# Packed bias for all layer-0 scores, with the next pair's maxima and shift half a head pair earlier

### What is the reference?

```python
attn = einsum('bqd,bkd->bqk', q, k) / sqrt(64)
attn = attn + rel_bias_h[..., :, None] + rel_bias_w[..., None, :]   # 32 + 32 values for each query
attn = softmax(attn, axis=-1)
out = einsum('bqk,bkd->bqd', attn, v)
```

### What was edited?

All layer-0 scores use four products, so both halves' packed tiles hold both column blocks: `packed0` doubles to the size of `packed1`, and its packing goes from 12 to 16 transfers. The first eight maxima of the second pair are made in the value projection, the others half a pair ahead. The shift for pair p+1 moves from unit 13 to unit 9 of pair p, between the value products of units 5 and 6; the low half of the bias is rounded behind the maxima of unit 10. Buffers and the order of SyncE's queue follow: `packed0` takes the place of weight slot 1, one bias set moves to weight slot 4, and the steps that finish the previous pair's output (normalise, out_hi, out_lo, invert) move to other units.

```diff
-PACKED_FROM = ([6, 12], [4, 10])
-BEFORE = [1, 1, 0] + [1] * 9 + [0, 0, 1, 1]
-BEFORE_FIRST = [1] * 13 + [0, 1, 1]
-BEHIND = [u in (1, 5, 9) for u in range(2 * QT)]
+BEFORE = [1] * 9 + [0] + [1] * 6
+BEFORE_FIRST = [1] * 8 + [0, 0] + [1] * 6
+BEHIND = [u == 1 for u in range(2 * QT)]
+IN_V = 8
+SHIFT_AT = 9
...
+V_AHEAD = [107 + 9 * (n // 2) for n in range(IN_V)]
...
-    return (192, 256)[h] * (p + 1)
+    return 256 * (p + 1)
...
-    packed = [m.put("packed0", [128, 2, HALF], F32R, at=slot_at[0]),
+    packed = [m.put("packed0", [128, 2, 2, HALF], F32R, at=slot_at[1]),
...
# SyncE
+            load_bias(1)
             for c in range(QK_CHUNKS, QK_CHUNKS + V_CHUNKS):
                 weights(0, c)
-            load_bias(1)
+            pack(0, 0)
             load_bias(2)
-            pack(0, 0)
-            pack(0, 1)
             for p in range(PAIRS):
-                if 0 < p < PAIRS - 2:
-                    load_bias(p + 2)
...
+                pack(p, 1)
+                if p:
+                    spread(0, p - 1, 1)
+                if p + 3 < PAIRS:
+                    load_bias(p + 3)
...
                 if p < LAST:
                     pack(p + 1, 0)
+                spread(0, p, 0)
...
# ScalarE
+                    if u == 8 and p < LAST:
+                        widen(p + 1)
+                    if u == SHIFT_AT and p < LAST:
+                        bias_hi(p + 1)
...
-                    if u == (11 if p else 12) and p < LAST:
-                        widen(p + 1)
-                    if u == (12 if p else 13) and p < LAST:
-                        bias_hi(p + 1)
...
# VectorE
-                    if p < LAST and u == 13:
+                    if p < LAST and u == SHIFT_AT:
                         shift(0, p + 1)
+                    if p < LAST and u == SHIFT_AT + 1:
                         bias_lo(p + 1)
...
-                    if u == (11 if p else 12):
+                    if p and u == 11:
+                        normalise(0, p - 1, 1)
+                    if u == 12:
                         invert(0, p, 0)
...
# TensorE
-                is_packed = f == 0 and u >= PACKED_FROM[p > 0][half] and (half == 1 or t >= QT // 2)
-                parts = 4 if f or is_packed else 5
+                parts = 4
...
-                    if is_packed and u in PACKED_FROM[p > 0] and k == 3:
+                    if f == 0 and u % QT == 0 and k == 3:
                         pe.wait_ge(pack_in[half], packed_no(p, half))
...
-                    if u == 13 and 0 < p < LAST:
-                        shift(0, p + 1)
                     if u % GROUPED == 1 and u > 1:
                         for e in range(u - GROUPED - 1, u - 1):
-                            if e == 10 and p == 0:
+                            if e == SHIFT_AT - 3 and p < LAST:
                                 shift(0, p + 1)
                             values(0, p, e)
```

More of the change, by code:

```diff
@@ L129, in max_at @@
     return k, 0, *key_span(k)
-BEFORE = [1, 1, 0] + [1] * 9 + [0, 0, 1, 1]
-BEFORE_FIRST = [1] * 13 + [0, 1, 1]
-BEHIND = [u in (1, 5, 9) for u in range(2 * QT)]
+BEFORE = [1] * 9 + [0] + [1] * 6
[3 more added lines that the diff above has]
+SHIFT_AT = 9
 def maxima_until(p, u):
-    n = 0
+    n = IN_V
     for q in range(p + 1):
@@ L143, in maxima_until @@
         for e in range(u + 1 if q == p else 2 * QT):
-            n += before[e] + BEHIND[e]
+            n += before[e] + (BEHIND[e] if q else 0)
     return min(n, LAST * 2 * QT)
 def maxima_around(p, u):
-    first = maxima_until(p, u - 1) if u else maxima_until(p - 1, 2 * QT - 1) if p else 0
+    first = maxima_until(p, u - 1) if u else maxima_until(p - 1, 2 * QT - 1) if p else IN_V
     n = min(first + (BEFORE if p else BEFORE_FIRST)[u], LAST * 2 * QT)
@@ L163 @@
 V_GROUPS = tuple(n * CT for n in VN)
-SLOTS = ([0, 1] * (CHUNKS // 2 - 1) + [0, 4], [0, 2, 3] + [1, 0, 2] * 3)
+SLOTS = ([0, 1] * 4 + [0, 0, 1, 4], [0, 2, 3] + [1, 0, 2] * 3)
 EVERY_CHUNK = [(f, c) for f in range(LAYERS) for c in range(CHUNKS)]
@@ L357, in build @@
         m.at += 12 * KB if s < 2 else 0
+    bias_at = [m.at + 12 * KB, one + 40 * KB, one + 36 * KB, m.at]
     slot_at.append(m.at)
@@ L361, in build @@
     w_lo.append(m.put("w_lo4", [128, CT, CHUNK], F32R, at=m.at + 6 * KB))
-    m.at += 12 * KB
-    bias_at = [m.at, one + 40 * KB, one + 36 * KB, slot_at[1]]
-    m.at += 8 * KB
+    m.at += 20 * KB
     b_hi, b_lo, b_hi_raw, b_lo_raw = [], [], [], []
@@ L600, in load_bias @@
                 s = SET_OF[0][p]
[L601 to L604, removed]
+                if p > 2:
+                    sp.wait_ge(pack_in[0], packed_no(p - 3, 0))
                     sp.wait_ge(pack_in[1], packed_no(p - 3, 1))
@@ L625, in pack @@
                 else:
-                    sp.wait_ge(v_mm, v_until(0))
+                    sp.wait_ge(v_mm, (2 * QT, v_until(0))[h])
                 cols = slice(h * HALF, (h + 1) * HALF)
@@ L633, in pack @@
                             rows = part[a + BLOCK * n:a + BLOCK * n + BLOCK, cols].bitcast(F32)
-                            if h:
-                                rows = rows.unsqueeze(1).to_broadcast([BLOCK, 2, HALF])
+                            rows = rows.unsqueeze(1).to_broadcast([BLOCK, 2, HALF])
                             sp.dma_start(to[b:b + BLOCK, n], rows).then_inc(pack_in[h], 16)
-                        for c in range(1 + h):
+                        for c in range(2):
                             at = a + SIDE + BLOCK * c
                             columns = part[at:at + BLOCK, cols].bitcast(F32)
-                            dst = to[b + SIDE:b + SIDE + BLOCK, :, c, :] if h else to[b + SIDE:b + SIDE + BLOCK]
-                            sp.dma_start(dst, columns.unsqueeze(1).to_broadcast([BLOCK, 2, HALF]))\
+                            sp.dma_start(to[b + SIDE:b + SIDE + BLOCK, :, c, :], columns.unsqueeze(1).to_broadcast([BLOCK, 2, HALF]))\
                                 .then_inc(pack_in[h], 16)
@@ L681, in _ @@
             send_g(5)
+            load_bias(1)
             for c in range(QK_CHUNKS, QK_CHUNKS + V_CHUNKS):
                 weights(0, c)
-            load_bias(1)
+            pack(0, 0)
             load_bias(2)
-            pack(0, 0)
-            pack(0, 1)
             for p in range(PAIRS):
-                if 0 < p < PAIRS - 2:
-                    load_bias(p + 2)
+                pack(p, 1)
[3 more added lines that the diff above has]
+                    load_bias(p + 3)
+                if p == LAST - 1:
+                    sp.wait_ge(shift_mm, LAST + 1)
+                    weights(0, 9)
+                    sp.wait_ge(pack_in[1], packed_no(LAST - 1, 1))
+                    weights(0, 11)
                 if p == LAST:
-                    pack(p, 1)
-                    spread(0, p - 1, 1)
                     sp.wait_ge(score_ok, unit_no(0, LAST, QT - 1))
                     weights(0, 10)
[L697 to L705, removed]
                 if p < LAST:
                     pack(p + 1, 0)
+                spread(0, p, 0)
             sp.wait_ge(pv_done, unit_no(0, LAST, UNITS[0] - 1))
@@ L941, in _ @@
                     weight_hi(0, QK_CHUNKS + 2)
+                if n in (4, 6):
+                    bias_turn(1, n // 5)
+                if n == 8:
+                    bias_first(0, 1)
                 if n == V_WIDE[0]:
@@ L945, in _ @@
                     bias_hi(0)
[L946 to L951, removed]
             for p in range(PAIRS):
@@ L960, in _ @@
                         sums_copy(0, p - 1, 1)
-                    if u == 4 and p:
+                    if u == 7 and p:
                         out_hi(0, p - 1, 0)
-                    if u == 5 and ahead:
-                        bias_turn(p + 2, 0)
+                    if u in (4, 5) and ahead:
+                        bias_turn(p + 2, u - 4)
+                    if u == 6 and ahead:
+                        bias_first(0, p + 2)
                     if u in (3, 13, 15) and p == LAST:
                         weight_hi(0, QK_CHUNKS + V_CHUNKS + (3, 13, 15).index(u))
[L967 to L971, removed]
+                    if u == 8 and p < LAST:
+                        widen(p + 1)
+                    if u == SHIFT_AT and p < LAST:
+                        bias_hi(p + 1)
                     if u == (10 if p == LAST else 9):
@@ L975, in _ @@
                         out_copy(0, p, 0)
-                    if u == (11 if p else 12) and p < LAST:
-                        widen(p + 1)
-                    if u == (12 if p else 13) and p < LAST:
-                        bias_hi(p + 1)
+                    if u == 12 and p:
+                        out_hi(0, p - 1, 1)
             last_out(0)
@@ L1249, in _ @@
                     shift(0, 0)
-            bias_lo(0)
+                for n in range(IN_V):
+                    if V_AHEAD[n] == at:
+                        if n == 2:
+                            bias_lo(0)
+                        head_maximum(n)
```

(25 more changed lines are left out.)

### What does the profiler show before the change?

How to read it: one execution, slowest core, us unless ns; L and a number is a source line. 1 busy time by engine, 2 the same in 40 slices (tenths; PEclk the granted TensorE clock), 3 DMA queues, 4 the chain that set the end, 5 groups by cost and what they waited for, 6 DMA issues and landing times.

```text
span 679.8 us, 10396 instructions; the slowest of 8 cores (673.6 to 679.8 us)
## 1 busy us (share of the span) xinstructions
PE 655.5 (96%) x4186; PEld 477.0 (70%) x4186; DVE 373.3 (55%) x467; ACT 275.9 (41%) x323; POOL 243.6 (36%) x117
## 2 busy tenths in 40 slices
PE   7899899999999999999999999898999999999998
PEld 2587677888997556556555565456888988996676
DVE  4754334245416677767776674372566455515753
ACT  0433334421255737657476455550024221235530
POOL 0200000000007768787888778991011000004620
PEclk9899999999999999999999999998999999998999
DMA  8211544111015225143351235524051121120112
GB/s 247 82 48 63 139 171 170 47 48 47 9 24 88 38 57 91 35 77 56 69 86 25 51 53 151 113 92 143 1 202 47 47 83 59 47 80 23 40 47 94
DMA packets 48335, 52.46 MB, mean 77 GB/s; under 512 B 31264, under 2 KB 36384, under 8 KB 48288
## 3 DMA queue, kind: packets, MB, share of 16 engines
q1 hardware_dynamic: 47904, 51.53, 29.0%
q10 hardware_dynamic: 384, 0.26, 0.1%
HBM read 29.75 MB, written 7.86 MB: 55 GB/s over the span
## 4 chain that ended last, share of the span: by engine, by line
PE 82%; POOL 6%; DVE 4%; DMA 3%; ACT 3%; issue 1%; SPq 0%; POOLq 0%; ACTq 0%
PE score L1524 14%; PE score L1374 13%; PE lot L1582 13%; PE score L1375 12%; PE score L1376 12%; PE lot L1447 9%; POOL acc L770 6%; DMA xin<-x_t 2%; PE lot L1596 2%; PE lot L1492 1%; DMA raw<-weights 1%; PE lot L1374 1%; PE lot L1375 1%; PE lot L1376 1%; PE lot L1411 1%
## 5 line engine op out<-in xcount | busy, mean ns | idle before, releaser
L770 POOL TENSOR_TENSOR acc<-acc,prob 128x1024 f32<-128x1024 f32 x72 | 181.3, 2518 | 11.7 <-ACT prob L898 1.9
L898 ACT ACTIVATE prob<-score 128x1024 f32<-128x1024 f32 (+4 forms) x126 | 114.5, 917 | 86.3 <-PE score L1524 85.4
L1112 DVE TENSOR_REDUCE max_part<-lot 128x1 f32<-128x512 f32 x160 | 102.5, 682 | 50.5 <-PE lot L1447 48.9
L1524 PE MATMUL score<-q_hi,k_both 64*128 64x512 f32 (+4 forms) x504 | 108.4, 386 | 2.5 <-ACT prob L898 2.5
L770 POOL TENSOR_TENSOR acc<-prob 128x1024 f32<-128x1024 f32 x12 | 29.0, 2416 | 215.6 <-ACT prob L898 183.5
L1582 PE MATMUL lot<-prob,v 128*64 128x512 f32 (+4 forms) x504 | 104.5, 552 | 0.0
L1524 PEld LDWEIGHTS score<-q_hi,k_both 64*128 64x128 f32 (+1 forms) x504 | 64.5, 185 | 24.3 <-ACT prob L898 9.8
L1447 PE MATMUL lot<-k_both,q_hi 64*128 64x512 f32 (+2 forms) x240 | 76.2, 403 | 2.6 <-DVE max_part L1112 1.8
L1026 DVE TENSOR_TENSOR w_lo<-raw,w_hi 128x1536 fp32r<-128x1536 f32 x22 | 42.0, 1908 | 61.9 <-ACT w_hi L796 61.9
L1524 PE MATMUL score<-q_lo,k_both 64*128 64x512 f32 (+4 forms) x252 | 71.5, 365 | 0.0
L1582 PEld LDWEIGHTS lot<-prob,v 128*64 128x64 f32 (+1 forms) x504 | 32.6, 138 | 52.8 <-issue 46.7
(11 more groups left out here) (132 smaller groups left out, 1347.1 us busy)
## 6 DMA issues: line engine op xcount, KB each, us to landing
raw<-weights SPq DMA_DIRECT2D x24, 768.0 KB, 4.8
g_mem<-g SPq DMA_DIRECT2D x6, 1024.0 KB, 4.6
kept<-recip SPq DMA_DIRECT2D x136, 32.0 KB, 1.9
packed<-b_hi SPq DMA_DIRECT2D x60, 64.0 KB, 2.4
packed<-b_lo SPq DMA_DIRECT2D x60, 64.0 KB, 2.4
xin<-x_t SPq DMA_DIRECT2D x6, 512.0 KB, 9.3
xr<-x_t SPq DMA_DIRECT2D x6, 512.0 KB, 5.4
b_lo_raw<-g_mem SPq DMA_DIRECT2D x12, 128.0 KB, 3.1
```

Of the source, the lines that this page charges most:

```text
L770: nc.gpsimd.tensor_tensor(acc[:, :, :], with_, now, ALU.add).then_inc(added, 1)
L898: nc.scalar.activation(prob_at(ug, keys, b - a), score[0:keys, slot_at_unit(f, ug), :, 0:b - a], ACT.Exp, scale=SCALE).then_inc(prob_ok, 1)
L1112: nc.vector.reduce_max(max_part[:, t, part, h:h + 1], lot[:, (2 * n + h) % 3, :], AX.X)\
L1524: return nc.tensor.matmul(out_of(h), w, x, start=(k == 0), stop=(k == parts - 1))
```

### What were the times without the change?

| | before |
|---|---|
| median of runs, us | 681.18 |
| profiled execution, us | 681.59 |
| span of its slowest core, us | 679.8 |
| TensorE busy | 655.5 us, 96% |
| VectorE busy | 373.3 us, 55% |
| ScalarE busy | 275.9 us, 41% |
| GpSimd busy | 243.6 us, 36% |
| granted TensorE clock, by core | 0.987 to 0.992 |
| chain that ended last | TensorE 82%, GpSimd 6%, VectorE 4%, DMA 3%, ScalarE 3% |

### Faster or slower?

Change in run time: +2.4%.

The changed kernel took 698.14 us (median; 696.42 to 710.48), before 681.18: the ratio is 1.0244 (95% interval 1.0226 to 1.0261), 16.6 us more. In some executions the cores of one die run at a lower granted clock and take longer, as in the 710.48 here; the ratios leave these out. The profiled execution took 698.61 us, its slowest core 696.8. Every core is slower, 690.0 to 696.8 us against 673.6 to 679.8.

The account below looks back on a forecast made before the run. The prediction took TensorE as nearly always busy in layer-0 attention, GpSimd binding only in the last pair. Its sum, -9.2 + 1.4 + 2 + 2 + 11 + 2, gave about +9, taken as +7 for overlap: 688 us, range 677 to 697.

Parts of the forecast that it names:

- five stalls: At each pair's first unit TensorE waits for packed0: 20 us of chain against about 18 of work, 11 us for five.
- The transfers and their landing: Packing after the low bias is rounded: 16 transfers at 0.59 us each, with 2.4 us to land, 11.5 us.
- The stall forecast for the first pair's packing: Wait for the first packing, counted together with VectorE's crowded units 10 to 13 as another 2 us.
- The forecast's other side: Low bias ready 2 to 3 us sooner than counted, packing in time, only the removed products remain: 676 us.
- Moving eight maxima into the value projection: Value projection is TensorE-bound too; half of the eight maxima leave the GpSimd-bound tail, which costs about 2 us.
- VectorE's crowded units: VectorE's units 10 to 13, which together with the first packing cost another 2 us.
- The removed products: One bias product per head in 40 units of the layer-0 pairs removed, 0.23 us per pair of them: 9.2 us less.
- The GpSimd tail: Last pair, the only one where GpSimd's additions bind; savings are lost there and work moved ahead of it costs time.
- the 1.4 us lost there: In the last pair, behind GpSimd, about 1.4 us of the 9.2 us from removed products is lost.
- the 4 us for later maxima and the earlier shift: Half the eight maxima leave the GpSimd-bound tail, about 2 us; the last shift stands ahead of it, about 2 more.

### Why was the prediction wrong: right in direction, but two costs on VectorE were missed?

The forecast was 688 us (677 to 697), slower by about 1%; measured were 698.1, slower by 2.4%. The main cause of the loss is that the moved maxima and the packing put TensorE behind VectorE and behind the transfers, and these waits exceed the products that were removed. Four kernels show it: with the high half of the bias (b_hi) packed as soon as it is rounded 6.9 of the 16.6 us came back, with VectorE's reciprocal, normalise and out_lo cut to a few columns 4.2 us, with both 11.0, and with the maxima of the value projection one by one instead of two by two 3.7.

- **Packing, forecast 11 us for five stalls: the mechanism holds, the size about.** TensorE stood 1.6, 1.8, 0.5, 0.5 and 3.3 us for packed tiles before pairs 1 to 5, 7.8 in all. Copying b_hi without waiting for b_lo gave 6.9 us back and left 3.9 us of wait before the last pair, whose maxima are done early while its packing is as long as any. The transfers and their landing, forecast at 11.5 us (16 at 0.59 and 2.4 add up to 11.8), took 12.0 to 12.1, and 13.2 and 13.4 where one took longer to issue. The stall forecast for the first pair's packing did not come. The forecast's other side, 676 us with the packing in time, adds up to 677 from its own terms, and the five stalls rule it out.
- **Moving eight maxima into the value projection, priced only by 2 us in the tail: the step that failed most.** It took a maximum to cost the same there as between scores, since both stages are TensorE's. Between scores a unit with a maximum lasts 1.36 to 1.39 us, against 0.91 for its eight score products, so a maximum adds some 0.5. In the projection two stand in a row with three banks for four halves, and TensorE waits 0.56 us for VectorE's reduction each time. The attention began 8.6 us later. One by one, with no such wait left, it began 5.4 us later, so the eight seem to cost more as work too than the 4 us that they would add between scores (an estimate, eight times 0.5). The first pair, with four maxima and ten units' products fewer, won only 3.2 us.
- **VectorE's crowded units, 2 us together with the first packing: under-sized.** VectorE needs two reductions of 0.69 us for a maximum, 1.38 us. A unit with five products and a maximum lasted 1.59 us, with four it lasts 1.36 to 1.39: the removed product took away the slack in which VectorE did its reciprocal (1.74 us), normalise (0.7 or 1.7, once 2.9) and low bias (1.4). Before, units 2, 12 and 13, with no maximum, stood by those, and no wait for VectorE in pairs 1 to 4 was over 0.2 us. Now these waits are 4.7 us of plain standing, and 4.2 us came back when the reciprocals, normalise and out_lo were cut to a few columns.
- **The removed products, 9.2 us: the work went, the time did not follow.** With b_hi packed first and VectorE's work cut, a pair takes 42.1 us, which is what it took with up to six more pairs of products. What keeps the last 1.4 us is not isolated by a run. Still in that trace are the low bias (1.4 us) behind the maximum of unit 10, a normalise that lasts over 1.1 us even on 32 columns, and a wait of 0.35 us in each pair for an exponential that stands behind ScalarE's first pass over a later pair's bias.
- **The GpSimd tail: the 1.4 us lost there held, the 4 us for later maxima and the earlier shift don't show.** The last pair has six units' products fewer and did not get shorter: from its first exponential to the end it is 264.9 us before and after on the slowest cores, and 263.7 and 265.4 on the mean of the eight. What the moved maxima and the shift cost ahead of that exponential no run isolates.
- **TensorE's clock, not in the sum.** On the slowest core the granted clock fell to 0.50 for 3.4 us behind the packing wait of 1.8 us, and that pair took 46.1 us; on the seven other cores, where it did not fall in this pair, it took 44.6 to 45.0. It fell on every core behind the wait before the last pair. With b_hi packed first it fell on no core ahead of that wait, and behind it on five of eight, so part of the 6.9 us is the clock's; how much no run isolates.

So the failing step is the treatment of TensorE's share (99% busy in these pairs before) as the only limit: the sum counted TensorE's products and one chain of transfers, and gave the engine beside it 2 us. The Trainium skill says in "Perfetto Trace Analysis", section "Identifying the Most-Contended Engine", that matmul busy time is no good measure of how near TensorE is to its limit. This trace agrees: TensorE is 96% busy before and 95% after, with 80 matmuls fewer and 17 us more.

The three causes shown by runs give 14.8 of the 16.6 us if they add up; only the first two were timed together, and there they do (11.0 for 6.9 and 4.2). The 3.3 to 3.9 us before the last pair, and the products' 9.2 us that did not show, were not taken apart further. Making units free of maxima where VectorE's reciprocal stands, tried in one place, made the kernel 2.6 us slower, since TensorE then reached the next two maxima before VectorE was through (2.8 us of wait in each of three pairs) and the clock fell behind these waits on some cores.

### What carries over to other kernels?

When two engines work in step, compare their times for one unit before taking work off the busier one: below the partner's time (here 1.38 us for VectorE's two reductions) a shorter unit turned slack into waits. And a wait that moves to the front of a stage is priced from the event that starts its chain: here shift, rounding, 16 transfers of 0.6 us one after another and 2.4 us of landing had the rest of a pair from unit 9 on to fit in, and did not. What is independent in such a chain (here the high half of the bias) should not wait for the last part of it.

### What did the runs show of the hardware?

A short normalise is not short beside GpSimd. In the kernel with b_hi packed first and VectorE's normalise and reciprocal cut to 32 and to 16 columns, VectorE's timeline has these operations (first fence), and GpSimd's the addition that was running when the first of them began (second):

```profile
305.20 1.28 DVE L1155 TENSOR_TENSOR kept<-kept 128x32 f32<-128x32 f32 x1
...
324.13 1.16 DVE L1155 TENSOR_TENSOR kept<-kept 128x32 f32<-128x32 f32 x1
...
326.41 0.24 DVE L1148 RECIPROCAL recip<-sums 128x16 f32<-128x16 f32 x1
```

```profile
304.07 2.37 POOL L760 TENSOR_TENSOR acc<-acc,prob 128x1024 f32<-128x1024 f32 x1
```

On 512 columns the product of two SBUF operands took 0.68 to 2.88 us in the layer-0 pairs of the changed kernel; on 32 it still took 1.16 to 1.28, once 2.38, while the reciprocal with one operand fell from 1.74 to 0.24. GpSimd's additions, 2.4 us and more each, run at the same time, and each of the eight products on 32 columns ended some 0.05 us after the addition that was running when it began (at 306.44 here). The Trainium skill says in "SBUF — State Buffer", section "SBUF: two separate sides", that a VectorE operation with two SBUF inputs and a GpSimd operation that reads SBUF share a port pair, and that the one that comes later waits for the whole of the other. These times fit that, though no run here took GpSimd's additions away.

A long wait can cost more than itself. In a kernel whose units 2 and 12 take no maximum and whose units 5 and 13 take one more, busy us (and instructions) of TensorE, its weight loads, VectorE, ScalarE and GpSimd, then the granted TensorE clock, in the stretch of a 2.76 us wait and in the next:

```profile
285.00:288.30 3.30, 0.59 (x5) 0.15 (x1) 3.30 (x4) 1.69 (x3) 3.15 (x2) 0.98 0.65 101
288.30:291.70 3.40, 3.35 (x9) 1.26 (x11) 2.74 (x4) 0.00 (x0) 3.12 (x2) 0.52 0.64 104
```

After TensorE had stood most of 3.3 us, the granted clock was 0.52 for the next 3.4 us, about the lower of its two levels (1.2 of 2.4 GHz), and products took 0.79 us that take 0.39 otherwise.

It does not fall behind each such wait. With the same units and the two other edits (b_hi packed first, the projection's maxima one by one), one core stood 2.78 us in pair 1 and 2.76 in pair 2; the same columns, from 0.4 us after the end of either wait:

```profile
281.00:284.40 3.40, 3.40 (x11) 1.00 (x10) 2.56 (x4) 0.00 (x0) 3.26 (x2) 0.50 0.51 87
327.20:330.60 3.40, 3.40 (x19) 1.06 (x16) 2.58 (x4) 0.00 (x0) 3.26 (x2) 1.00 0.64 100
```

TensorE has 11 products in the first 3.4 us and 19 in the second, and the pairs took 46.2 and 44.6 us. On the slowest core of the same execution, with 6.8 us at 0.50 behind each wait, they took 47.5 to 47.7. So 3.4 us at the lower level cost some 1.6 us here.
